# One more chunk of a down projection ahead of the wait for the first expert's rows

### Which function is being tuned?

```python
xg = xf[dispatch]                                   # 8 experts x 1280 rows
gate = silu(einsum('ech,ehi->eci', xg, rg))
up = einsum('ech,ehi->eci', xg, ru)
eout = einsum('eci,eih->ech', gate * up, rd)
routed = zeros_like(xf).at[dispatch.reshape(-1)].add(contrib.reshape(-1, h))
shared = silu(x @ sg) * (x @ su) @ sd               # every row
x = layernorm(x + shared + routed)
```

### Which lines change?

The third chunk (number 2) of the last `spread_down` is issued ahead of the second stage, with chunks 0 and 1, and no longer between the first expert's two `turn_rows`. The fourth chunk (number 3) takes its place there, and nothing is left between the second `turn_rows` and `gate_up`.

```diff
@@ -2495,7 +2495,7 @@
             spread_pair(AGAIN, 0)
             for f in range(1, 8):
                 spread_pair(AGAIN, f)
-            spread_down(AGAIN, (0, 1))
+            spread_down(AGAIN, (0, 1, 2))
 
             def turn_late(n):
 
@@ -2542,9 +2542,8 @@
                     ins.then_inc(e_dn, 1)
                 if e == 0:
                     turn_rows(0, 0, (0, 1))
-                    spread_down(AGAIN, (2,))
+                    spread_down(AGAIN, (3,))
                     turn_rows(0, 0, (2,))
-                    spread_down(AGAIN, (3,))
                 gate_up(0)
                 if within(e, 0, E - 2):
                     turn_rows(e + 1, 1 - par, (0, 1))
```

### What does the profiler show before the change?

How to read it: one execution, slowest core, us unless ns; L and a number is a source line. 1 busy time by engine, 2 the same in 40 slices (tenths; PEclk the granted TensorE clock), 3 DMA queues, 4 the chain that set the end, 5 groups by cost and what they waited for, 6 DMA issues and landing times.

```text
span 812.5 us, 27612 instructions
## 1 busy us (share of the span) xinstructions
PE 761.6 (94%) x10798; PEld 615.9 (76%) x10798; DVE 587.9 (72%) x1865; ACT 379.5 (47%) x826; POOL 441.8 (54%) x446
## 2 busy tenths in 40 slices
PE   5878999999999999999998889889999999999993
PEld 3666777777777777777777666778899998899883
DVE  7486888989889898898989998734444445444683
ACT  6433655647556574664744432123332233333583
POOL 6541344546344463444645675662877777876332
PEclk9998999999999999999999999999999999999997
DMA  5155243342533425334233332122554344443554
GB/s 149 45 174 180 83 111 96 84 116 55 126 83 91 118 52 131 75 97 107 65 104 91 91 80 70 40 80 85 105 101 98 49 79 99 69 56 43 150 128 145
DMA packets 73712, 77.18 MB, mean 95 GB/s; under 512 B 11955, under 2 KB 54762, under 8 KB 73584
## 3 DMA queue, kind: packets, MB, share of 16 engines
q1 hardware_dynamic: 56488, 59.15, 27.3%
q0 software_dynamic: 17024, 16.28, 11.1%
q10 hardware_dynamic: 72, 0.00, 0.0%
HBM read 23.99 MB, written 28.89 MB: 65 GB/s over the span
## 4 chain that ended last, share of the span: by engine, by line
PE 70%; DVE 17%; issue 6%; DMA 3%; SPq 2%; POOL 2%; ACT 1%; DVEq 0%; POOLq 0%; ACTq 0%
PE bank L1958 5%; PE energy_and_gate_banks L2540 4%; PE bank L2540 4%; PE bank L1960 4%; PE bank L1959 4%; PE energy_and_gate_banks L1958 4%; DVE EM L1348 3%; PE energy_banks L1958 3%; PE bank L1999 3%; PE energy_banks L1960 3%; PE energy_banks L1959 3%; PE energy_banks L2054 3%; PE energy_and_gate_banks L1960 3%; PE energy_and_gate_banks L1959 3%; PE energy_and_gate_banks L2090 3%
## 5 line engine op out<-in xcount | busy, mean ns | idle before, releaser
L707 POOL DMA_INDIRECT dispatched_rows<-x,slot x128 | 137.0, 1070 | 192.4 <-PE energy_banks L2054 99.6
L847 POOL DMA_INDIRECT summed_rows<-VP,goal_i x80 | 123.8, 1548 | 42.6 <-issue 22.7
L1224 ACT ACTIVATE sq<-energy_banks 128x512 f32<-128x512 f32 (+1 forms) x96 | 50.6, 527 | 120.2 <-PE energy_banks L1960 116.6
L933 ACT ACTIVATE hidden_rounded<-sf 128x512 fp32r<-128x512 f32 x88 | 55.3, 628 | 59.5 <-DVE sf L1378 53.9
L923 ACT ACTIVATE sf<-energy_and_gate_banks 128x512 f32<-128x512 f32 x88 | 52.5, 596 | 56.0 <-PE energy_and_gate_banks L1960 55.8
L1378 DVE TENSOR_TENSOR sf<-sf,bank 128x512 f32<-128x512 f32 x88 | 60.2, 684 | 15.9 <-PE bank L1960 14.5
L1348 DVE TENSOR_TENSOR EM<-energy_and_gate_banks,causal 128x512 f32<-128x512 f32 x64 | 44.0, 687 | 14.3 <-PE energy_banks L2079 12.8
L1958 PE MATMUL energy_and_gate_banks<-xgT_hi,ws_hi 128*128 128x512 f32 x108 | 51.6, 478 | 1.6 <-issue 0.6
L1958 PE MATMUL bank<-xgT_hi,ws_hi 128*128 128x512 f32 x108 | 45.7, 424 | 5.0 <-DVE sf L1378 3.5
L1830 DVE TENSOR_TENSOR he<-sq,bank 128x512 f32<-128x512 f32 (+1 forms) x48 | 28.8, 599 | 27.1 <-PE bank L1960 22.3
L1348 DVE TENSOR_TENSOR EM<-energy_banks,causal 128x512 f32<-128x512 f32 x64 | 43.5, 680 | 0.0
(11 more groups left out here) (271 smaller groups left out, 2275.0 us busy)
## 6 DMA issues: line engine op xcount, KB each, us to landing
QM<-QT SPq DMA_DIRECT2D x248, 32.0 KB
dispatched_rows<-empty POOLq DMA_DIRECT2D x8, 655.0 KB
QM<-dispatched_rows SPq DMA_DIRECT2D x8, 655.0 KB
QT<-sq SPq DMA_DIRECT2D x40, 128.0 KB
KT<-sq SPq DMA_DIRECT2D x40, 128.0 KB
VP<-QM SPq DMA_DIRECT2D x20, 256.0 KB
xin<-in_x SPq DMA_DIRECT2D x16, 256.0 KB, 4.0
QM<-summed_rows SPq DMA_DIRECT2D x16, 256.0 KB, 2.9
```

The source lines that it names most:

```text
L707: g.indirect_dma_start(out=xg_d, out_offset=bass.IndirectOffsetOnAxis(ap=slot[:, n % 2, j:j + 1], axis=0), in_=x1[:, n % 2, j % NC, :], in ...
L847: g.indirect_dma_start(out=sum_d, out_offset=bass.IndirectOffsetOnAxis(ap=goal_i[:, par, t:t + 1], axis=0), in_=ye[:, par, t, :], in_offse ...
L933: a.activation(hs_hi[:, f], sf[:, n % SF], ACT.Copy).then_inc(a_hh, 1)
```

### How fast was the old version?

| | |
|---|---|
| time, median of 3 runs | 809.69 us (808.01 to 811.25) |
| profiled execution | 814.28 us, span 812.5 us |
| TensorE (PE) busy | 761.6 us, 94% |
| VectorE (DVE) busy | 587.9 us, 72% |
| GpSimd (POOL) busy | 441.8 us, 54% |
| ScalarE (ACT) busy | 379.5 us, 47% |
| chain that ended last | PE 70%, DVE 17%, issue 6%, DMA 3% |

### What was expected?

TensorE was taken as the bound, idle for 2.05 us until the first expert's rows land. Filled wait 1.77 us plus clock 1.45 us make 3.22 us, so 809.69 us becomes about 806.5 us, range 804.6 to 808.9 us.

### What happened to the run time?

Run time stayed within half a per cent, down by 0.36%.

The changed kernel takes 807.83 us (median of 22 runs, 804.03 to 811.04), the kernel before 810.62 us in the same comparison (22 runs, 807.41 to 813.46). The ratio is 0.9964 with a 95% interval of 0.9949 to 0.998, so the change saves 0.36%, or 810.62 x 0.0036 = 2.9 us (1.6 to 4.1 us).

The account below looks back on a forecast made before the run.

Parts of the forecast that it names:

- the filled wait: TensorE's 2.05 us wait for the first expert's rows: the moved chunk fills 1.77 us of it, leaving 0.28 us.
- the whole forecast: From the idle stretch to the kernel's end: 1.77 us of wait plus 1.45 us of clock, 3.22 us in sum.
- The rows landed when they had landed before: First expert's rows from HBM: GpSimd's dispatches and a DMA need nothing from the moved chunk, so landing time should stay.
- The clock, forecast at 1.45 us: Behind the idle stretch, at 546 to 547 us: without the fall to 0.50, a chunk takes 1.96 us, not 3.41 us.
- That the fall belongs to the wait: Behind the idle stretch: if the clock's fall answers that idleness, 0.28 us of it should not bring the fall.
- a clock that falls all the same: Behind the shortened wait: the clock still falls, only the first term of 1.77 us is left, time 807.9 us.
- The slower outcome: First expert's work meets splits, loads and store worse, or clock falls again: about 810.8 us; chance 0.03 of over 0.5% slower.
- the gain reaches the end nearly whole: From the stretch to the end: TensorE waits only 0.9 us in all, so its gain should arrive nearly whole.

### Why was the prediction right, and which of its terms was too large?

**Main cause.** The kernel got faster because the moved chunk fills the idle stretch of TensorE in front of the first expert's rows: the wait for the rows' DMA went from 2.05 us to 0.31 us in the first pair of traces (1.90 to 2.16 us over four traces of before, 0.18 to 0.31 us over three of after). The second part of the gain is the half clock, which came behind the long wait in three of the four traces of the kernel before and behind the short one in none of the three of the changed kernel. In the traces the stretch from the start of the chunks to the first gate matmul (the first matmul of the first expert's gate projection) shrank from 11.64 to 8.60 us in the mean. Measured over 22 runs each, the change saves 2.9 us (1.6 to 4.1 us); this interval holds the filled wait alone (1.77 us) as well as the whole forecast (3.22 us), so that the clock has a share in the gain is shown by the traces, and not by the times.

**The filled wait, forecast at 1.77 us, held.** One chunk of 16 passes lengthens a sequence by 1.77 us at full clock, which fitted into 2.05 us and left 0.31 us of wait, where 0.28 us were forecast. Compared at full clock on both sides, the second trace of the kernel before took 10.53 us from the start of its chunks to the first gate, and the changed kernel 8.60 us in the mean of three: 1.9 us less. The first trace of the changed kernel shows 2.86 us from the first transpose to the first gate (547.38 - 544.52), that trace of before 4.64 us (545.28 - 540.64): 1.78 us less, and the rest is that the rows landed some 0.1 us later there.

**The rows landed when they had landed before.** The prediction said that their arrival asks nothing of the chunk. They were first used 5.76 us behind the start of the chunks before, and 5.80 us behind it after; over all eleven traces, with one to four chunks in front, it is 5.61 to 5.87 us. TensorE's order doesn't touch the chain of dispatches and load that brings them.

**The clock, forecast at 1.45 us, was too large as a term of the sum, as far as four traces tell.** The prediction took the fall of the clock from one trace and counted it as if it came every time; that is the step that was mis-sized. Of the four traces of the kernel before, all with a wait of about 2 us, three show the granted clock at 0.50 (1.2 of 2.4 GHz) for over 3 us, and the other (the second) keeps it at 1.00 here; the distance is 12.0 us with the fall (12.05, 12.06 and 11.90) and 10.53 us without it, so one fall costs 1.5 us. Counted at three times in four it is 1.5 x 3/4 = 1.1 us, and with the filled wait 1.77 + 1.1 = 2.9 us. The means of the distances give 11.64 - 8.60 = 3.0 us; the forecast was 3.22 us. The rate of three in four rests on four traces and is rough, and the timed 2.9 us (1.6 to 4.1 us) can't tell a term of 1.1 us from one of 1.45 us. The Trainium skill (TensorE: Matmul & The Clock Gate, Part 1: The HAM clock gate) says that the array's clock is gated by how busy TensorE has just been, with 1.2 and 2.4 GHz as its two states; the traces agree, with 0.50 only behind a wait of 1.90 us or more, and 1.00 in this stretch behind every shorter one. Of the number of slow matmuls at the start of a kernel it says that it is "run-variable"; here a fall in the middle of a kernel varied too: it came in three traces of four.

**That the fall belongs to the wait was right.** With the wait filled by a useless copy of the same chunk, and every pass of before still behind the transposes, the chunk there took 1.95 us and not 3.41 us, and the clock stayed at 1.00. That copy gains by the clock alone: it took 10.40 us to the first gate, where the kernel before without a fall took 10.53 us. With the wait at 3.84 us the clock fell; with 1.11 us (half a chunk moved) and 1.07 us (all four chunks in front) it did not. Over all traces it fell in 4 of 5 with a long wait and in 0 of 6 with a short one. In every kernel the transposes stand right behind the wait, so whether the wait alone would lower the clock, without them, is not shown. The times of the single variants are too wide to show the share of the clock: with the copy the kernel took 808.74 us, ratio 0.9994 (0.9973 to 1.0014).

**The time in us** was forecast at 806.5 from a median of 809.69 us; it came out at 807.83 against 810.62 us. Of the 1.3 us between forecast and result, 810.62 - 809.69 = 0.9 us is the base, and 0.4 us the gain (3.22 us forecast, 810.62 - 807.83 = 2.8 us between the medians), which is far less than the width of the interval. That 807.83 us lies next to the 807.9 us given for a clock that falls all the same is chance: the base had moved, and in three traces of the changed kernel the clock did not fall.

**The slower outcome didn't come about.** It had been feared that the first expert's work, started earlier, would meet the sum's store and the weight splits in a worse order, or that the clock would fall elsewhere in the second stage. VectorE adds the bank of the moved projection to the rows at 548.42 us, and no wait of TensorE for it shows; TensorE waits for 0.9 us in all behind the stretch, before and after, and the clock from 550 to 780 us is 1.00 in both.

**That the gain reaches the end nearly whole** was argued from TensorE's waits of 0.9 us, and that covers only the way to its last matmuls. So far it holds to a few hundredths: from the first gate to the start of TensorE's last group of matmuls it is 244.47 to 244.53 us in all eleven traces, whatever the order of the chunks. Behind that start, stores and loads of the last stage set the end, and this remainder has two lengths, 14.7 to 15.1 us in five traces and 16.8 to 17.4 us in six, as told below; the prediction had no term for it. Of the kernel before one trace in four has the longer one, and of the changed kernel all three. For this reason, and because the chunks start some 1.7 us later in them, the whole spans of the traces show no gain (807.3 us in the mean of four, 807.6 us in the mean of three). Were the longer remainder bound to the change in these shares, 3.0 - 3/4 x 2.4 = 1.2 us of the gain would be left, which is less than the timed 1.6 to 4.1 us; so the times speak against it, but it was not settled.

### What carries over to other kernels?

Look for an in-order engine's wait for a DMA, and put work of known length that is ready and has no reader in a hurry in front of it, up to the length of the wait and no more: here, by the traces, three chunks in front took 8.60 us, all four 9.41 us, because the fourth is needed as cover for the next wait (the times of 807.83 and 807.11 us can't tell the two apart). A wait on TensorE can cost more than its own length, as the clock behind it may fall; count that by how often it comes, from several traces of the same kernel, and not from one. A gain of 0.4% is seen in the distance between two landmarks of one engine long before it is seen in the time of the whole: the spans of seven traces hid it here, and 22 runs of each kernel show it. And an engine's waits say nothing of what follows its last instruction; what sets the end there has to be looked at by itself.

### What did the runs show that was not expected?

**The half clock behind the same wait is a matter of the execution.** With waits of 2.05, 2.16, 2.06 and 1.90 us in four traces of one kernel, the clock fell in the first, third and fourth. The longest of the four waits (2.16 us) is the one that went without it.

**The last stretch has two lengths.** From the first gate to the end the kernel before took 812.5 - 550.62 = 261.9 us in its first trace and 804.6 - 545.28 = 259.3 us in its second, by the same program. The loads of the third stage (one at a time; by the program each waits until the result whose store was issued just before it has landed) show where. In the first trace of the kernel before:

```profile
776.06 0.33 SPq L568 DMA_DIRECT2D QM<-summed_rows  x1
...
781.29 0.33 SPq L568 DMA_DIRECT2D QM<-summed_rows  x1
...
784.88 0.33 SPq L568 DMA_DIRECT2D QM<-summed_rows  x1
...
789.44 0.33 SPq L568 DMA_DIRECT2D QM<-summed_rows  x1
```

and in its second:

```profile
774.30 0.33 SPq L568 DMA_DIRECT2D QM<-summed_rows  x1
...
777.79 0.33 SPq L568 DMA_DIRECT2D QM<-summed_rows  x1
...
781.46 0.33 SPq L568 DMA_DIRECT2D QM<-summed_rows  x1
...
785.11 0.33 SPq L568 DMA_DIRECT2D QM<-summed_rows  x1
```

The loads follow each other by 3.6 us, but in the first trace two of the steps are 781.29 - 776.06 = 5.2 us and 789.44 - 784.88 = 4.6 us, where the second has 3.5 and 3.7 us; that is 2.6 us in all. The waits of these loads for the stores, from 758 us to the end, say the same (total us, times, longest), first for the first trace and then for the second:

```profile
SPq L568 <- DMA out_x<-QM: 29.3, 10, 4.4
...
SPq L568 <- DMA out_x<-QM: 26.8, 10, 2.9
```

The longest wait for a store is 2.9 to 3.0 us in the five traces of the shorter length and 4.0 to 4.4 us in the six of the longer. The kernels with all four chunks in front and with the chunk done twice had the shorter length, those with half a chunk and with one chunk in front the longer. What makes a store land late in one trace and not in another stays open.

**The start varies as much as the change is worth.** The same chunks start at 533.97 to 538.57 us in the four traces of the kernel before; its granted clock between 60 and 100 us was 0.91 in the first, 0.96 in the second, 1.00 in the third and 0.99 in the fourth. The three traces of the changed kernel start at 538.70, 537.66 and 535.75 us, with 0.83, 0.85 and 1.00; the later starts go with the lower clocks, roughly.
